# Gauss attention: the squares of queries and keys formed by ScalarE straight from PSUM

## Time and profile before

| what | before |
|---|---|
| median of 3 runs | 1870.27 us (1865.05 to 1871.9) |
| the profiled execution | 1867.49 us, span of its slowest core 1865.7 us |
| TensorE matmul busy | 1664.0 us (89%) |
| VectorE busy | 1187.9 us (64%) |
| ScalarE busy | 1072.7 us (57%) |
| GpSimd busy | 550.7 us (30%) |
| copy of the projection, VectorE, L1327 | 32 of about 1.22 us, between 674.5 and 1296.5 us |
| square, GpSimd, L1060 | 32 of 1893 ns, 60.6 us in all |
| first exponential, ScalarE, L1267, 128x1024 from PSUM | 256 of 1107 ns, 270.7 us in all |

### The profile page before, as it was taken

The page is one execution under the profiler, slowest core; times in us unless marked ns, Lnnn a source line. Parts: engine busy times, 40 slices in busy tenths (PEclk is TensorE's granted clock), DMA queues, the critical chain, the costliest instruction groups (busy, mean ns, idle before and its releaser), DMA issues. The chain is left out here.

```text
span 1865.7 us, 44074 instructions; the slowest of 8 cores (1854.1 to 1865.7 us)
## 1 busy us (share of the span) xinstructions
PE 1664.0 (89%) x19114; PEld 945.0 (51%) x19114; DVE 1187.9 (64%) x2381; ACT 1072.7 (57%) x1422; POOL 550.7 (30%) x428
## 2 busy tenths in 40 slices
PE   2999999999999559999999999999593899979998
PEld 1666666667666323333333333333251245548896
DVE  4677777677776446777777777776313767425663
ACT  1455555555555328777877887887431056645663
POOL 0034433433443433444443443443203201010000
PEclk9999999999999869999999999999895589987999
DMA  6332342233220011200001110000004322000001
GB/s 175 86 73 67 69 106 63 67 87 89 61 67 19 23 31 37 93 33 12 18 12 57 34 40 13 18 12 6 4 1 81 63 53 53 2 1 3 4 5 29
DMA packets 77068, 82.39 MB, mean 44 GB/s; under 512 B 54716, under 2 KB 57532, under 8 KB 75836
## 3 DMA queue, kind: packets, MB, share of 16 engines
q1 hardware_dynamic: 76872, 79.54, 17.6%
HBM read 65.79 MB, written 13.73 MB: 43 GB/s over the span
## 5 line engine op out<-in xcount | busy, mean ns | idle before, releaser
L1267 ACT ACTIVATE b_e<-b_scores,b_k 128x1024 f32<-128x1024 f32 x256 | 270.7, 1107 | 165.1 <-PE b_scores L1191 163.8
L1191 PE MATMUL b_scores<-b_qa,b_ka 64*128 64x512 f32 x1024 | 256.0, 618 | 2.3 <-DVE b_k L1339 2.3
L1276 ACT ACTIVATE b_e<-b_e 128x2048 f32<-128x2048 f32 x128 | 244.7, 1911 | 10.4
L1198 PE MATMUL b_attn<-b_e,b_xn 128*64 128x512 f32 x1024 | 247.9, 605 | 1.5 <-ACT b_e L1276 1.5
L1056 POOL TENSOR_TENSOR b_st<-b_st,b_minus_half 128x8 f32<-128x8 f32 x64 | 105.0, 1641 | 179.7 <-DVE b_st L1307 179.7
L1198 PEld LDWEIGHTS b_attn<-b_e,b_xn 128*64 128x64 f32 x1024 | 62.1, 136 | 172.0 <-issue 141.5
L1191 PEld LDWEIGHTS b_scores<-b_qa,b_ka 64*128 64x128 f32 x1024 | 88.6, 187 | 110.1 <-issue 101.8
L2334 DVE TENSOR_REDUCE c_top<-c_rows 128x1 f32<-128x512 f32 (+3 forms) x192 | 102.1, 554 | 49.5 <-PE c_rows L2007 30.8
L2227 ACT ACTIVATE c_p<-c_keys 128x512 f32<-128x512 f32 (+3 forms) x192 | 89.9, 491 | 69.2 <-PE c_keys L2026 43.7
L2597 DVE COPY g_filt<-g_made 128x512 f32<-128x512 f32 x64 | 79.5, 1322 | 62.7 <-PE g_made L2534 62.5
L244 POOL TENSOR_TENSOR a_st<-a_st,a_minus_half 128x2 f32<-128x2 f32 x32 | 22.5, 703 | 323.3 <-DVE a_st L754 246.6
(11 more groups left out here) (359 smaller groups left out, 3495.2 us busy)
## 6 DMA issues: line engine op xcount, KB each, us to landing
a_image<-xp_dram SPq DMA_DIRECT2D x64, 289.0 KB, 7.5
a_xs<-xc_dram SPq DMA_DIRECT2D x16, 512.0 KB, 6.6
a_xr<-x_dram SPq DMA_DIRECT2D x32, 256.0 KB, 9.2
x_scratch<-a_x SPq DMA_DIRECT2D x32, 256.0 KB, 3.0
b_x2in<-x_scratch SPq DMA_DIRECT2D x32, 256.0 KB, 2.7
b_m_in<-stu_m_dram SPq DMA_DIRECT2D x4, 2048.0 KB, 9.0
bounce_scratch<-c_parts SPq DMA_DIRECT2D x8, 384.0 KB, 4.2
c_qs<-bounce_scratch SPq DMA_DIRECT2D x24, 128.0 KB, 4.8
```

Source lines behind the costliest of these rows:

```text
L1191: t = pe.matmul(scores[:, kb % 2, h * HT:(h + 1) * HT], ka[rows, m % 2, kb * P:(kb + 1) * P], qa[rows, m % 2, :], start=True, stop=True)
L1198: t = pe.matmul(attn[h * C:(h + 1) * C, m % 2, :], xn[:, m % 3, token_block(kb), :], e2[:, kb % 4, h * HT:(h + 1) * HT], start=(kb == 0), ...
L1267: act.activation(e1[:, kb % 4], scores[:, kb % 2], ACT.Exp, bias=k2[:, m % 2, kb * 32:kb * 32 + 1]).then_inc(S["e1"], 1)
L1276: act.activation(e2[:, pair], e1[:, pair], ACT.Exp).then_inc(S["e2"], 2)
```

```diff
--- before.py
+++ after.py
@@ -980,7 +980,7 @@
         t3_stored = [sem(f"t3_stored{h}") for h in range(2)]
         dve_chain = sem("dve_chain")
         S = {n: sem(n) for n in """set_up half fused fused_ev turned turned_ev keys_w w_ready cen0 cen1 sqr0 sqr1 sum0 sum1 rstd0 rstd1 xn0 xn1
-            xn_t xt_ev qk qk_ev qk_sqr g ka_ev aux_mm rows s e1 e2 av ot o_t om t3_ready gram gram_ev xn3_t xt3_ev wx wx_ev
+            xn_t xt_ev qk qk_sqr g ka_ev aux_mm rows s e1 e2 av ot o_t om t3_ready gram gram_ev xn3_t xt3_ev wx wx_ev
             quarter root gate_top gate_exp pieces""".split()}
         filter_loads = ((alt.ap(), "stu_alt"), (sigma.ap(), "stu_sigma"), (logits.ap(), "stu_logits"), (covers.ap(), "stu_covers"),
                         (w.basis.ap(), "stu_basis"), (w.phis[:, :, 0:SPECTRAL], "stu_phi"), (w.phis[:, :, 2 * SPECTRAL:ROWS_F], "stu_taps"),
@@ -1055,10 +1055,6 @@
                 pool.wait_ge(S[f"sum{k}"], m + 1)
                 pool.tensor_tensor(st[k][:, 2], st[k][:, 3], minus_half.ap(), ALU.pow).then_inc(S[f"rstd{k}"], 1)
 
-            def square_qk(m):
-                pool.wait_ge(S["qk_ev"], m + 1)
-                pool.tensor_tensor(qk.ap(), qk.ap(), qk.ap(), ALU.mult).then_inc(S["qk_sqr"], 1)
-
             def residual(m):
                 pool.wait_ge(S["om"], m + 1)
                 if m >= 2:
@@ -1075,14 +1071,10 @@
             for m in range(2):
                 square(0, m)
                 rstd(0, m)
-                if m == 0:
-                    square_qk(0)
             for m in range(ALL):
-                last, start = m == ALL - 1, m + 2 < ALL
+                start = m + 2 < ALL
                 if m == 4:
                     root()
-                if not last:
-                    square_qk(m + 1)
                 if start:
                     square(0, m + 2)
                     rstd(0, m + 2)
@@ -1134,7 +1126,7 @@
 
             def project_keys(m):
 
-                pe.wait_ge(S["qk_ev"], m + 1)
+                pe.wait_ge(S["qk_sqr"], m + 1)
                 for h in range(2):
                     rows = slice(h * C, (h + 1) * C)
                     t = pe.matmul(work[:, h, :], w_keys[rows, :], qa[rows, m % 2, :], start=True, stop=True)
@@ -1142,7 +1134,6 @@
 
             def norms(m):
 
-                pe.wait_ge(S["qk_sqr"], m + 1)
                 pe.wait_ge(S["ka_ev"], m + 1)
                 for q in range(4):
                     pe.matmul(work[32 * q:32 * q + 32, 0, 0:256], minus[0:C, :], qk[0:C, q // 2, q % 2 * 256:(q % 2 + 1) * 256],
@@ -1242,7 +1233,7 @@
 
                     if step == 0 and m:
                         if not last:
-                            pe.wait_ge(S["qk_ev"], m + 2)
+                            pe.wait_ge(S["qk_sqr"], m + 2)
                         out_values(m - 1)
                     if step == 1 and m >= 2:
                         moments(m - 2)
@@ -1275,10 +1266,15 @@
                 pair = slice(group % 2 * 2, group % 2 * 2 + 2)
                 act.activation(e2[:, pair], e1[:, pair], ACT.Exp).then_inc(S["e2"], 2)
 
+            def squares(m):
+                act.wait_ge(S["qk"], m + 1)
+                act.activation(qk.ap(), work.ap(), ACT.Square).then_inc(S["qk_sqr"], 1)
+
             def gate_exponential():
                 act.wait_ge(S["gate_top"], 1)
                 act.activation(gate[:, 2], gate[:, 1], ACT.Exp).then_inc(S["gate_exp"], 1)
 
+            squares(0)
             for m in range(ALL):
                 act.wait_ge(S["rows"], m + 1)
                 if m == 5:
@@ -1286,6 +1282,8 @@
                 for group in range(KB // 2):
                     for kb in (2 * group, 2 * group + 1):
                         first_exp(m, kb)
+                    if group == 1 and m + 1 < ALL:
+                        squares(m + 1)
                     second_exps(m, group)
 
         @block.vector
@@ -1321,10 +1319,6 @@
             def transposed(m):
                 dve.wait_ge(S["xn_t"], m + 1)
                 dve.tensor_copy(qa[:, m % 2], work[:, 0, :]).then_inc(S["xt_ev"], 1)
-
-            def projected(m):
-                dve.wait_ge(S["qk"], m + 1)
-                dve.tensor_copy(qk.ap(), work.ap()).then_inc(S["qk_ev"], 1)
 
             def keys(m):
                 dve.wait_ge(S["g"], m + 1)
@@ -1440,7 +1434,6 @@
             sum_squares(0, 0)
             normalise(0, 0)
             transposed(0)
-            projected(0)
             keys(0)
             begin(1)
             norms(0)
@@ -1452,8 +1445,6 @@
                 last, start = m == ALL - 1, m + 2 < ALL
                 if m:
                     take_output(m - 1)
-                if not last:
-                    projected(m + 1)
                 if start:
                     begin(m + 2)
                 if m:
```

## The result

The changed kernel takes 1855.22 us (median of 4 runs, 1854.52 to 1857.66) against 1871.09 us before (4 runs, 1865.05 to 1872.7): a ratio of 0.9923, 95% interval 0.9899 to 0.9948. The profiled execution took 1854.65 us, its slowest core a span of 1852.9 us. Executions in which part of the cores ran clearly slower at a lower granted clock are left out of every ratio.

A forecast was written before the change was run, and what follows sets the result against it. TensorE was taken to bound the attention stage. Some 0.38 us a sample (0.29 wait, about 0.1 overlap) times 31 samples gives 12 us off, with other removed work counted as idle time: 1858 us, range 1850 to 1867.

The forecast's parts named there:

- What bounds the stage: Attention stage: TensorE sets the time, busy 98.86 us of 100 at granted clock 1.00; ScalarE 79.57, VectorE 76.12.
- Square on ScalarE without harm: ScalarE, each sample: one added Square of 1.06 us, no table reload, swallowed by 1.67 us idle before the next exponential.
- the output product would start no later: TensorE: its weight load waited for the copy until 917.38; the Square would end near 917.1, the copy ended at 917.33.
- Size of the wait: TensorE's key projection, waiting for the division's result: 0.29 us idle and about 0.1 more, some 0.38 us times 31 samples.
- the overlap: TensorE: without its wait, the key projection can also run over the end of the scores before it, about 0.1 us.
- the number of samples: Attention stage: the saving of some 0.38 us was taken to recur in 31 samples, giving 12 us.
- both delays ahead of the division: VectorE: the 1.21 us copy goes, and the centring no longer takes 1.89 us beside GpSimd's product.
- The way to be slower: ScalarE meets projection or scores late, so the Square's 1.06 us falls on TensorE's path 31 times: about 1903 us; slower 0.05.

## Why the prediction was right in its cause and its total, and mis-sized a step

**The main cause of the gain** is the order of events on VectorE. Ahead of the division of the sample before, VectorE had to copy the projection (1.21 us) and to centre a later sample, which took 1.89 us instead of 0.69, because GpSimd's product ran beside it. The division's result frees the PSUM tile that the key projection writes, and TensorE, which sets the time of this stage, waited for it. With the whole change the stage became 12.3 us shorter (622.2 to 609.9 us, from the first projection to the last, on one core). Without its first period, which scatters from core to core, it is 12.2 us on all eight cores (605.4 to 593.2); with nothing but the division put ahead of the centring, and all the work of the kernel before still in place, it is 9.7 of these 12.2 us.

**What bounds the stage: right.** TensorE was forecast as the limit, and it went from 98.86 to 100.00 us busy of 100 at a granted clock of 1.00. Only time given back to TensorE counted.

**Square on ScalarE without harm: right.** It was forecast at 1.06 us, without a new table load, and swallowed by the 1.67 us in which ScalarE waited for scores. It took 1.02 us, there is one table load as before, and 0.90 us of idle time are left there. That the output product would start no later came out too. Counted from the start of the projection, the Square ended 0.43 us sooner than the copy had (2.38 and 2.81 us), but the output product started only 0.04 us sooner (2.82 and 2.86 us), as TensorE was busy until then weighing the values of two blocks (until about 917.4 us before and 911.1 us after, by the rows below).

**Size of the wait: too small by a third, and not the same in each sample.** The forecast was 0.38 us a sample, 0.29 of idle TensorE and about 0.1 of overlap with the scores, times 31. In the sample that was read the gain was 0.60 us. These are TensorE's rows of it, first before, then after (projection, values, scores, values; the output product starts behind the first values, at 917.38 and 911.05, the key projection behind the scores, at 920.75 and 913.96):

```profile
914.52 1.02 PE L1132 MATMUL b_work<-b_qa,b_w_sq 64*128 64x512 f32 x4
...
915.47 1.94 PE L1198 MATMUL b_attn<-b_e,b_xn 128*64 128x512 f32 x8
...
918.47 1.99 PE L1191 MATMUL b_scores<-b_qa,b_ka 64*128 64x512 f32 x8
...
921.81 1.94 PE L1198 MATMUL b_attn<-b_e,b_xn 128*64 128x512 f32 x8
```
```profile
908.23 1.02 PE L1124 MATMUL b_work<-b_qa,b_w_sq 64*128 64x512 f32 x4
...
909.18 1.94 PE L1189 MATMUL b_attn<-b_e,b_xn 128*64 128x512 f32 x8
...
912.14 1.99 PE L1182 MATMUL b_scores<-b_qa,b_ka 64*128 64x512 f32 x8
...
914.92 1.94 PE L1189 MATMUL b_attn<-b_e,b_xn 128*64 128x512 f32 x8
```

From the scores to the key projection it is 2.28 and 1.82 us, 0.46 less; 0.29 of that had been shown as idle, as forecast, and 0.17 is overlap. From the key projection to the next values it is 0.10 less (1.06 and 0.96 us), as its first weights are now loaded while the scores still run, and 0.04 are at the output product. So the mis-sized term is the overlap: 0.27 us where 0.1 was put. The other mis-sized term is the number of samples: the profile of the kernel before shows TensorE waiting for the division in 15 samples (4.3 us in all), not in 31. The sample that was read is of the costlier kind, as VectorE mixes filters for 1.28 us ahead of its division. Such samples number twelve, 7.2 us; nine without that mixing, or with a short one, gave 0.08 to 0.09 us each; and the first ten periods gave 4.2 us. The sum of 12.2 us met the forecast of 12 by luck: a term too small was multiplied by too many samples.

**Two delays, either of which would have sufficed in the steady samples.** The forecast counted on both delays ahead of the division going: the copy (1.21 us) and the part of the centring that was spent beside the product (1.20 us). After the change the division had 1.37 us to spare (1.02 us of idle VectorE before it, 0.35 us between its end at 913.18 and the key projection's first weight load at 913.53). Both delays together were 2.4 us, so each alone fits: with the copy kept on VectorE and only GpSimd's product gone, the mixing samples took 19.63 to 19.65 us; with the product kept and only the copy moved to ScalarE, 19.59 to 19.60; with the whole change 19.58 to 19.60; before 20.19 to 20.20. Over the whole stage neither gave all of the gain: 9.7 and 11.6 of the 12.2 us, for the reason that follows.

**A second, small cause that the forecast left out.** It took no gain from the output product. In three early samples VectorE had come late to the copy, so that the output product waited 1.7 us in all; these waits stay when the copy is kept on VectorE, and go when ScalarE reads the projection, by copy or by Square. From the second projection to the last, the two variants that kept the copy on VectorE took 595.7 to 595.8 us, the one that only moved it to ScalarE 593.7, the whole change 593.2. So with GpSimd's product gone in both, the release by ScalarE is worth 2.5 us over that by VectorE; with the copy moved in both, taking the product away is worth 0.5 us, in three early samples in which the centring was still held beside it.

**The way to be slower: priced right by chance.** It was forecast that 1903 us would follow if ScalarE met the projection or the scores late. In the change it did not. With the Square put behind the second exponentials of its two blocks, the output product waited for it 46.2 us in 30 samples, and the one run took 1903.23 us. But there the period rose by 1.61 us above that of the changed kernel (19.59 to 21.20 us in the steady samples), where the forecast had put 1.06 us in 31 samples on top of the kernel before; so the agreement of the totals is chance.

## What to carry to other kernels

When one buffer serves several products in turn, look for what stands ahead of the release in the releasing engine's queue: putting the short release ahead of the long, unurgent work gave 9.7 of 12.2 us here, without removing anything. Read the period of several samples before one wait is multiplied by their number; here the gain ranged from nothing to 1.62 us. And an engine with idle time can take work over only at a place in its order where the work still ends in time: here the same Square, put one step later, behind the second exponentials, made the stage 47.5 us longer.

## What the runs showed of the hardware that was not expected

GpSimd's product and VectorE's centring, both with two operands in SBUF, hardly overlap: the one that starts second is held. With the product first, the centring took 1.89 us instead of 0.69; in each of 30 samples on all eight cores of the kernel before it ended 0.54 to 0.55 us behind the product's end, some 0.14 us less than its usual time. With the copy moved to ScalarE the centring could start 0.16 us ahead; it then kept its 0.69 us, and the product took 2.28 us instead of 1.89. The division's multiplication (of the output by the reciprocal), which has one operand in PSUM, took its usual 0.69 us beside the same GpSimd product. The Trainium skill, "GPSIMD Engine Reference", section "Specifications", says that GpSimd shares its SBUF interfaces with VectorE, with contention for VectorE instructions that have two SBUF inputs, among others; the trace agrees: the centring (0.69 to 1.89 us) was held, the division's multiplication was not.
